# Expert blocks beside far-edge gathers: the input load moved one block ahead

### What is the reference?

```python
e = leaky_relu(a_src[src] + a_dst[dst], 0.2)
ee = exp(e - segment_max(e, dst)[dst])
alpha = ee / (segment_sum(ee, dst)[dst] + 1e-16)
agg = segment_sum(h[src] * alpha[:, :, None], dst) + b_gat
scores = layernorm(agg).reshape(M, HEADS, NUM_EXPERTS).mean(1)
topk_s, topk_i = top_k(scores, 2); w = softmax(topk_s)
for ei in range(NUM_EXPERTS):
    g = where(topk_i == ei, w, 0.0).sum(-1)
    hh = gelu(x @ W1[ei] + b1[ei])
    out = out + g[..., None] * (hh @ W2[ei] + b2[ei])
```

### What does the change do?

Each block issues the load of the block behind it, into the other buffer, before its own Gelus; the first input is loaded at the start of the near group. Each buffer has its own semaphore. The last block loads a block of padding, which is filled with zeros at the program's start, and GpSimd waits for that load before it reuses the memory. `EPI` stays as it is.

```diff
-    n.moe_in, n.moe_ys, n.moe_ev, n.y_st = [sem(s) for s in ("moe_in", "moe_ys", "moe_ev", "y_st",)]
+    n.moe_ys, n.moe_ev, n.y_st = [sem(s) for s in ("moe_ys", "moe_ev", "y_st",)]; n.moe_in=[sem(f"moe_in{i}") for i in range(2)]
...
-    if g==0: act.wait_ge(n.moe_w,112); act.wait_ge(fill_done,FILLS)
+    if g==0: act.wait_ge(n.moe_w,112); act.wait_ge(fill_done,FILLS); experts_input(act,n,d,0,0)
...
-    pool.wait_ge(n.fo_st,32); pool.wait_ge(n.y_st,16*NCK+1)
+    pool.wait_ge(n.fo_st,32); pool.wait_ge(n.y_st,16*NCK+1); pool.wait_ge(n.moe_in[0],8*NCK+16)
...
+def experts_input(act,n,d,j,s):
+
+    act.dma_start(n.TNC[:,s,:],d["TNT"][:,bass.ds(j*512,512)]).then_inc(n.moe_in[s],16)
 def experts_act(act,n,PSB,d,base,i,k,q):
 
     j=i*k+(base+q); s=q%2
-    act.wait_ge(n.moe_ys,j*4+1)
-    act.dma_start(n.TNC[:,s,:],d["TNT"][:,bass.ds(j*512,512)]).then_inc(n.moe_in,16)
+    experts_input(act,n,d,j+1,1-s)
...
-            pe.wait_ge(n.moe_in,j*16+16)
+            pe.wait_ge(n.moe_in[s],(i*(k//2)+(base+q)//2)*16+16)
...
+    sp.dma_start(d["TNT"][:,NODES:NODES+512],m.zero[:,:]).then_inc(m.fill_done,16)
...
-FILLS=16*(448+4); KPAD0=64; KPIT=KPAD0+COLS+P; IPIT=COLS+P
+FILLS=16*(448+5); KPAD0=64; KPIT=KPAD0+COLS+P; IPIT=COLS+P
```

### What does the profiler show before the change?

The page is one execution under the profiler, slowest core; times in us unless marked ns, Lnnn a source line. Parts: engine busy times, 40 slices in busy tenths (PEclk is TensorE's granted clock), DMA queues, the critical chain, the costliest instruction groups (busy, mean ns, idle before and its releaser), DMA issues.

```text
span 5246.6 us, 85449 instructions
## 1 busy us (share of the span) xinstructions
PE 2881.7 (55%) x31261; PEld 1762.7 (34%) x31264; DVE 3354.8 (64%) x6725; ACT 1486.8 (28%) x3910; POOL 1958.8 (37%) x1949
## 2 busy tenths in 40 slices
PE   0001111288776698777987779877306665671033
PEld 0001111277422576325763258622202222221033
DVE  9999999978677687585875868757271001001088
ACT  0000000066410465303763047620003333330000
POOL 0000000045154153033777767200276664644740
PEclk9996555699875798876998779986557787785565
DMA  4990000111111200002111130000432222222055
GB/s 168 381 381 13 0 0 0 52 32 35 21 30 31 58 19 13 1 1 56 20 13 19 18 54 5 3 1 0 55 106 57 70 69 71 65 61 71 10 178 172
DMA packets 315820, 316.26 MB, mean 60 GB/s; under 512 B 134156, under 2 KB 234200, under 8 KB 306232
## 3 DMA queue, kind: packets, MB, share of 16 engines
q1 hardware_dynamic: 174008, 197.50, 11.5%
q10 hardware_dynamic: 78336, 81.27, 5.4%
q0 software_dynamic: 63104, 32.48, 4.3%
HBM read 110.48 MB, written 208.96 MB: 61 GB/s over the span
## 4 chain that ended last, share of the span: by engine, by line
PE 41%; DVE 28%; DVEq 11%; issue 5%; ACT 5%; DMA 5%; POOL 4%; ACTq 1%; SPq 0%; POOLq 0%
PE PSB L1290 6%; DVE SA_ L1468 5%; PE PSB L1294 4%; PE PSB L384 3%; DVE SA_ L1458 3%; PE PSB L698 3%; DMA VPAD<-s_TNT 3%; PE PSB L680 3%; PE PSB L368 2%; ACT PRX L305 2%; PE PSB L354 2%; PE PSB L538 2%; DVEq L1559 2%; POOL SA_ L1054 2%; PE PSB L526 2%
## 5 line engine op out<-in xcount | busy, mean ns | idle before, releaser
L912 POOL DMA_INDIRECT SA_<-s_SK,BLKI x256 | 292.6, 1143 | 1428.9 <-DVE BLKI L1616 1027.1
L1044 POOL DMA_INDIRECT SA_<-s_T,GIX x512 | 495.0, 967 | 286.1 <-issue 154.2
L1023 POOL DMA_INDIRECT SA_<-s_T,GIX x512 | 505.7, 988 | 164.0 <-issue 154.8
L1582 PE MATMUL PSB<-ident,SA_ 128*128 128x128 f32 x448 | 83.2, 369 | 858.2 <-DVE SA_ L1549 595.9
L973 DVE TENSOR_TENSOR SB_<-SA_,SB_ 128x1024 f32<-128x1024 f32 x16 | 19.6, 1228 | 710.2 <-ACT SB_ L990 710.2
L1290 PE MATMUL PSB<-VPAD,EH 128*128 128x512 f32 x512 | 303.4, 759 | 276.5 <-DMA VPAD<-s_TNT 276.5
L305 ACT ACTIVATE PRX<-PSB,MX 128x144 f32<-128x144 f32 x1024 | 376.2, 380 | 272.8 <-DVE MX L224 271.5
L1012 POOL DMA_INDIRECT s_AEXP<-fill,SIX x256 | 268.0, 1047 | 336.9 <-DVE SA_ L599 239.9
L1582 PEld LDWEIGHTS PSB<-ident,SA_ 128*128 128x128 f32 x448 | 77.4, 198 | 863.7 <-DVE SA_ L1549 599.9
L1490 ACT ACTIVATE SA_<-PSB 128x256 f32<-128x256 f32 x112 | 43.1, 385 | 896.4 <-PE PSB L1582 894.3
L384 PE MATMUL PSB<-ident,PRX 128*72 128x128 f32 x2048 | 278.7, 280 | 27.4 <-DVE PRX L230 27.2
(11 more groups left out here) (423 smaller groups left out, 7420.4 us busy)
## 6 DMA issues: line engine op xcount, KB each, us to landing
s_R<-zero SPq DMA_DIRECT2D x384, 256.0 KB, 3.1
s_Y<-VPAD ACTq DMA_DIRECT2D x32, 1024.0 KB, 4.4
s_AEXP<-zero SPq DMA_DIRECT2D x64, 256.0 KB, 3.1
SA_<-s_T,GIX POOLq DMA_INDIRECT x1024
SB_<-s_Y SPq DMA_DIRECT2D x16, 1024.0 KB, 5.1
SA_<-s_Y SPq DMA_DIRECT2D x16, 1024.0 KB, 6.7
s_R<-XPAD ACTq DMA_DIRECT2D x16, 768.0 KB, 3.9
SA_<-in_x SPq DMA_DIRECT2D x16, 512.0 KB, 9.7
```

The source lines that it names most:

```text
L912: pool.indirect_dma_start(out=m.SI[:,o*BLK:(o+1)*BLK],out_offset=None,in_=d["SK"],in_offset=IOA(ap=m.BLKI[:,c,t:t+1],axis=0)).then_inc(n.l ...
L1023: pool.indirect_dma_start(out=n.GA[:,s,c,:],out_offset=None,in_=d["T0"],in_offset=IOA(ap=n.GIX[s][:,c:c+1],axis=0)).then_inc(n.gath[s],16)
L1044: pool.indirect_dma_start(out=n.GF[:,s,c,:],out_offset=None,in_=d["T1"],in_offset=IOA(ap=n.GIX[s][:,c:c+1],axis=0)).then_inc(n.gath[s],16)
```

### How long did it take before?

| | us |
|---|---|
| median of 3 runs | 5245.81 (5241.45 to 5249.24) |
| profiled execution, own time | 5248.18 |
| its span | 5246.6 |
| busy PE | 2881.7 (55%) |
| busy DVE | 3354.8 (64%) |
| busy ACT | 1486.8 (28%) |
| busy POOL | 1958.8 (37%) |

### Faster or slower?

Run time went down by 4.2%.

The changed kernel takes 5024.38 us (median of 4 runs, 5010.25 to 5031.74) against 5243.63 us before (4 runs, 5234.86 to 5249.24): a ratio of 0.958, 95% interval 0.9554 to 0.9606. The profiled run has a span of 5030.2 us, 216.4 us less than the one before.

The account below looks back on a forecast made before the run. The prediction took the expert blocks to set the pace before and GpSimd's gathers after: 5246 less its waits of 131.9 + 103.7 = 236 us gives 5010 us, plus about 10 us for the first and last chunks: 5020 us, range 5003 to 5070.

Parts of the forecast that it names:

- The limit and the floor: Far stage: GpSimd's 64 gathers, 79 us per chunk, become the limit; at most its waits, 236 us, go, leaving 5010 us.
- The price of a gather: GpSimd's far row gathers: 1.24 us each, so 64 of them take 79 us per chunk.
- the 66 to 79 us foretold: Far stage: four expert blocks plus some 10 to 15 us for their chunk.
- The 10 us left over: Far stage: about 10 us of GpSimd's 236 us of waits remain, for the first and last chunks.
- the early start: Expert blocks: TensorE can start the next first layer while ScalarE still evicts or a chunk holds it; no separate size.
- the load wait: Expert blocks: TensorE's wait for input, about 4.6 us times 32 blocks, or 147 us, goes.
- 14 to 16 us per block: Changed expert block on TensorE: sixteen matmuls at 0.86 us are 13.8 us, estimated as 14 to 16 us.
- The way to slower: Expert blocks: TensorE, busy without pause, gets the low clock; 27.5 us per block, end near 5385 us; slower given 0.02.

### Why was the prediction right in its time, and which step was wrong?

The forecast was 5020 us, 5003 to 5070; measured were 5024.38 us, 0.958 of the time before (0.9554 to 0.9606).

**The main cause.** In the far stage GpSimd gathers the rows of eight chunks, 64 gathers each, and can refill a buffer only behind the chunk that used it, which stood behind four expert blocks in ScalarE's order. The load one block ahead cut a block from 22.4 us to 13.7 us, and four blocks with their chunk from 102.4 to 70.8 us, less than GpSimd's 83.0 us for 64 gathers. GpSimd stopped waiting: its wait inside the gathers went from 131.9 us to nothing, its wait for the last chunk, ahead of the far group's first end, from 103.7 us to nothing. The sum closes: the gathers, first to last, took 783.9 us before and 666.6 us after, 117.3 us less; the last wait gave some 103 us; in the profiled runs the stage began 5.9 us later after the change (3853.7 against 3847.8 us). That leaves 215 us, and the span fell by 216.4 us. Two runs show that this is the cause: with one second-layer matmul of two left out of each expert, the kernel before took 5129.1 us in place of 5243.6, with GpSimd's two waits 112 us shorter, and the changed kernel took 5021.1 us, with no gain. Before, the blocks set the pace; after, the gathers do.

**The limit and the floor were right.** The prediction said that GpSimd's 64 gathers of 1.24 us, 79 us per chunk, would become the limit, and that no more than its two waits, 236 us, could be won, which put the floor at 5010 us. In the changed kernel GpSimd has no idle time in the far gathers but its 0.3 us of issue. The price of a gather was a little short: 512 of them took 507.8 us and 156.1 us of issue, 1.30 us each and 83.0 us per chunk. ScalarE's own pace was 70.8 us per chunk (its Exp tables were loaded at 4077.94 and, four chunks on, at 4361.32 us; before, at 4035.12 and 4444.69, which is 102.4 us per chunk), within the 66 to 79 us foretold. The rows gathered behind the last chunk followed unchanged: the gather of the far group's first end moved from 4770.1 to 4555.5 us, 214.6 us, nearly as much as the end of the kernel.

**The 10 us left over had the wrong reason.** The prediction set them aside for the first and the last chunk, and GpSimd waits at neither. In the profiled runs 19 us of the 236 were lost (235.6 - 216.4). Most of it is in the gathers themselves, which gave 117.3 us and not 131.9: their busy time rose from 495.0 to 507.8 us and their issue by 1.9 us. Another 5.9 us is the later start of the stage, which varies between traces. The prediction allowed 10 us for a loss that it placed elsewhere, so that 5020 us came this close is in part luck.

**The step that was wrong: the share of the early start.** The prediction priced the load wait at 4.6 us a block, 147 us in all, and left the rest of the block's gain to TensorE starting the next first layer early. That the first matmuls were slow after the wait it named, but it put no price on that: it counted all sixteen matmuls of the new block at the fast 0.86 us. So its 14 to 16 us per block came out (13.73 measured), but without a reason for the faster first layer. With the load ahead but the early start taken back, the kernel took 5042.1 us (ratio 0.9609, 0.9571 to 0.9647), where 5097 us were expected by that price: the block was 15.45 us, and the first layer took 6.97 us in place of some 9.5. With the load wait kept, but TensorE given work of no use during it, the kernel before took 5181.9 us (0.9883, 0.9854 to 0.9913), and its block was 20.05 us, with a first layer of 6.97 us. So, taken in this order, of the 8.7 us that a block lost, 2.35 us were the low clock after the wait (22.4 - 20.05), 4.6 us the wait itself (20.05 - 15.45) and 1.7 us the late start (15.45 - 13.73). The early load alone is worth 7.0 us a block, enough to bring four blocks and a chunk to 76.8 us, below GpSimd's pace. The early start is worth about 19 us, in GpSimd's wait for the last chunk (18.7 us without it, none with it), by the two traces; the times do not resolve it.

The Trainium skill, page "TensorE: Matmul & The Clock Gate", section "HAM oscillation — how this bites in real kernels", tells of a matmul loop that waits for each next tile from memory, and so starts every tile at the low clock. The trace before agrees: the granted clock was 0.50 in the first 4.75 us after an idle stretch of 6.2 us, and all 32 first layers took 8.65 to 10.07 us there, against the 6.97 us without the idle stretch.

**The way to slower did not come.** The prediction named one, that TensorE, busy without a pause, would be granted the low clock. From 4048.96 to 4076.43 us it was busy for all of 27.47 us, and the clock was 1.00:

```profile
4048.96:4076.43 27.47, 27.47 (x66) 12.16 (x65) 0.00 (x0) 15.83 (x24) 20.80 (x22) 1.00 0.36 104
```

Over the whole expert stage the granted clock was 0.80 before (3950 to 4745 us; the last second-layer matmul starts at 4744.2) and 0.90 after (3950 to 4510 us).

### What carries over to other kernels?

Price a change by who waits for the chain that it shortens: here four blocks and their chunk became 31.6 us shorter (102.4 - 70.8), about 250 us over the eight chunks by that estimate, and 216 us reached the end, because the gathers beside them were the next limit. A load that TensorE waits for can cost more than the wait, here 2.35 us of low clock on top of 4.6 us; look at the granted clock right behind the wait before setting a price. The Trainium skill, page "DMA: Bandwidth & Descriptors", section "Rules for kernel authors", says to issue a DMA early and wait for its semaphore late; here the load still takes 4.6 us to land, and no engine waits for it.

### What did the runs show of the hardware that was not expected?

TensorE kept the high clock across short pauses: in the run with the early start taken back it paused 1.37 us ahead of a first layer and the granted clock in it was 1.00; behind a chunk, after 18.3 us of idle, it was 0.72 over the whole first layer of 9.63 us:

```profile
3951.50:3958.47 6.97, 6.97 (x16) 3.15 (x17) 0.00 (x0) 4.78 (x7) 5.45 (x6) 1.00 0.60 198
4086.99:4096.62 9.63, 9.63 (x16) 4.14 (x17) 1.99 (x6) 6.06 (x8) 7.44 (x8) 0.72 0.21 41
```

Gathers took longer where GpSimd no longer paused for VectorE: 512 of them were busy for 495.0 to 496.5 us in the three kernels in which it waited inside the gathers, and for 504.1 to 509.3 us in the three in which it did not. In the changed kernel the gathers beside no work of VectorE took 0.94 us on the mean and none over 1.3 us. All 15 that took 1.7 to 2.1 us stand beside VectorE's work on a chunk; before there were six, as GpSimd was idle, or done with these gathers, during the rest of that work. Two of the 15, and the scan past whose end the second runs:

```profile
4080.23 1.71 POOL L1044 DMA_INDIRECT SA_<-s_T,GIX  x1 [0.30 <-issue]
...
4084.89 2.12 POOL L1044 DMA_INDIRECT SA_<-s_T,GIX  x1 [0.31 <-issue]
```

```profile
4082.22 4.01 DVE L978 TENSOR_TENSOR_SCAN XPAD<-SB_,XPAD 128x64 f32<-128x64 f32 x16
```

Thirteen of the 15 run past the end of such a scan and have the chunk's store issued in them, while the gathers that lie wholly inside a scan took 0.94 to 1.1 us. Whether VectorE's work, or the stores and loads around a chunk, makes them longer was not tried.
